# Block end moved into the passage between two stages of a perceiver layer; first two chunks taken in another way

## Chip, cores and metric

The kernel runs on one core of one Trainium2 chip. The metric is the device time of one execution in microseconds (us), as the median of several.

## What is computed

```python
x = x + xattn(layernorm(x), ctx, ...)      # x (128, 32, 256), ctx (128, 257, 256)
x = x + attn(layernorm(x), A, Bp, Cp, Dp, Wg, bg, gamma, beta)
x = x + ffn(layernorm(x), fast_b, w_fc, w_proj, u, v, gate)

def attn(x, ...):                          # gate, linear scan over the 32 tokens, layer norm
    xg = x * sigmoid(x @ Wg.T + bg)
    s = einsum('bdn,dnm->bdm', s, A) + xt[..., None] * Bp       # per token t
    y = einsum('bdn,dn->bd', s, Cp) + Dp * xt                   # per token t
    y = y + xg
    return (y - mean(y)) * rsqrt(var(y) + 1e-5) * gamma + beta

def ffn(x, ...):
    h = bitlinear(x, w_fc) + gate * (x @ v.T @ fast_b.T @ u.T)  # 256 -> 1024
    r = maximum(h, 0.0)
    return bitlinear(r * r, w_proj)                             # 1024 -> 256
```

`bitlinear` rounds the weights to -1, 0, 1 with a scale per row.

## The kernel before

The 4096 tokens are 32 groups of 128 (4 batches of 32 tokens). **The first block** runs cross attention and the gate of the second stage group by group, and writes the gated tokens to DRAM (`gated_tokens`). The scan over 32 tokens is a product with a Toeplitz matrix per channel: `scan_load` brings the gated tokens back by channel quarter, 16 scan blocks (`scan_block`, 4 for each of 4 pieces of 8 groups) are multiplied into a ring of six PSUM banks, ScalarE copies each (`y_block`), and SyncE stores the pieces to DRAM (`scan_quarters`). `y_load(c)` reads them back by token, a chunk `c` of 4 groups at a time. There are 8 chunks, and two buffers for `y` (`y_in`, `y_second`). The weights of the last stage are rounded by VectorE (`ternary`) and turned by TensorE (`weight_turn`, 11 turns, copied by `weight_copy`).

For each chunk the layer norm of `y` is added to `resid` and the next layer norm taken from that: `y_sums`, `y_moments` (VectorE), `deviation_y`, `lower_y` (GpSimd: a power for 1/deviation, two small products for `shift_y`), `norm_y` (ScalarE, two halves), `times_gamma` (GpSimd, two halves), `add_y` (VectorE, gives x2), `x_sums`, `x_moments` (VectorE), `deviation_x`, `lower_x` (GpSimd), `norm_x` (ScalarE, two halves, gives `xn`). Chunk 0 is done in the first block, on VectorE, apart from the two powers.

**The last block** is the feed-forward stage. For each chunk TensorE turns `xn` (`turn_in`), ScalarE and VectorE split it into two parts (`split_hi`, `split_lo`: `xn_hi`, `xn_lo`), TensorE makes the low-rank product (`low_rank`; `low_rank_hi` and `low_rank_parts` give `lr_parts`). Then come 8 tiles `m`: `hidden(c, m)` (4 matmuls and a fifth that needs `lr_parts` at tile 0), relu (ScalarE), `square` (VectorE), `square_hi` (ScalarE, one tile later), `square_lo` (GpSimd), and `project(c, m)`, three tiles behind `hidden`. Every engine works through its queue in the order of the loops `for c`, `for m`, which is written out by hand: the work for the chunks ahead is hung on tiles by conditions on `c` and `m`. `hidden` of a tile waits for the `square` of the tile two before it. `low_rank(c + 1)` stands at tile 7, `turn_in(c + 1)` at tile 4, `add_y(c + 2)` at tile 7, all with the same numbers in each chunk. Each block ends for all engines together.

In the first block SyncE's queue ends thus (before):

```python
sp.wait_ge(gated_stored[0], 16 * (GROUPS // 2))
scan_load(sp, GROUPS - 2, 1)
sp.wait_ge(scan_copied, BLOCKS)
store_half(sp, 0)
store_half(sp, 1)
sp.wait_ge(first_stored[0], 16 * NB)
y_load(sp, 0)
step(GROUPS + 1, 0, ())          # stores the gated tokens of group 31
```

## Time and profile before

| | |
|---|---|
| median of 3 runs | 539.46 us (538.26 to 541.32) |
| profiled execution | 538.2 us, of which the span of the trace is 536.0 us |
| mean granted TensorE clock | 0.977 of full speed |
| busy share of the span | TensorE 89%, VectorE 78%, ScalarE 67%, GpSimd 64% |
| scan blocks of the first block | 338.1 to 366.9 us of the span |
| end of the first block | 370.6 us |
| last stage | 370.9 to 536.0 us |
| stretches of 19.00 us, one for each chunk | from 394.4 to 508.4 us |

The trace is of one execution; times in it count from its start. A busy share is an average over stages with different limits, so what counts is which wait ends last in a stage. PE is TensorE, DVE VectorE, ACT ScalarE, POOL GpSimd, and SPq SyncE's queue. A row of a timeline merges neighbouring instructions of one kind (x4); in brackets stands the idle time of the engine before it, and what ended it.

### The profile page before, as it was taken

The numbers are of one execution on the slowest core, as the hardware profiler recorded it, in microseconds if no ns is written. First come the engines' busy times: TensorE is split into PE (matmuls) and PEld (weight loads), VectorE is DVE, ScalarE is ACT, GpSimd is POOL, SyncE is SP. The second block draws the span as 40 slices with busy tenths as digits, with TensorE's granted clock in tenths as the row PEclk, the third lists the DMA queues.
The fourth block names the chain that finished last, engine by engine and source line by source line (L and its number), as shares of the span: only waits on it lengthen the run. The fifth ranks groups of instructions, "written<-read, shape, count | busy, mean of one in ns | idle before, by whom it ended". The sixth has DMA issues, their size and how long they took to land. (4 is left out here: it accounts for less than half of the span.)

```text
span 536.0 us, 13439 instructions
## 1 busy us (share of the span) xinstructions
PE 479.5 (89%) x4310; PEld 402.3 (75%) x4310; DVE 419.3 (78%) x1159; ACT 359.2 (67%) x854; POOL 343.7 (64%) x444
## 2 busy tenths in 40 slices
PE   3397899999999999999999978947799999999996
PEld 2275687878887877687787867836588888888885
DVE  1488988888888999999998875375677987988654
ACT  2565578676776767677676767645578768768753
POOL 2377767676775757756756654502578878888653
PEclk9789899999999999999999999988899999999999
DMA  6634355756484564555555668385203033021102
GB/s 213 191 117 153 118 164 161 218 161 215 141 235 135 179 167 133 198 145 137 197 140 144 194 200 175 67 205 180 90 1 80 1 80 79 27 55 39 41 1 78
DMA packets 77972, 70.38 MB, mean 131 GB/s; under 512 B 40000, under 2 KB 60752, under 8 KB 77392
## 3 DMA queue, kind: packets, MB, share of 16 engines
q1 hardware_dynamic: 77904, 69.54, 45.5%
q8 instruction: 35, 0.57, 0.5%
q14 instruction: 33, 0.27, 0.1%
HBM read 56.87 MB, written 12.65 MB: 130 GB/s over the span
## 5 line engine op out<-in xcount | busy, mean ns | idle before, releaser
L1668 POOL TENSOR_TENSOR sq_lo<-scan_x,sq_hi 128x512 fp32r<-128x512 f32 x63 | 82.7, 1312 | 33.4 <-ACT sq_hi L1640 33.4
L718 PE MATMUL turn_ps<-ident,ctxn 128*128 128x128 f32 x512 | 71.2, 284 | 4.3 <-DMA ctxn<-in_ctx 4.3
L718 PEld LDWEIGHTS turn_ps<-ident,ctxn 128*128 128x128 f32 x512 | 59.0, 145 | 18.2 <-issue 13.6
L946 ACT COPY ctxT<-turn_ps 128x512 f32<-128x512 f32 x128 | 68.1, 582 | 5.4 <-PE turn_ps L718 5.4
L1632 ACT ACTIVATE relu<-fc_ps,fc_square 128x512 f32<-128x512 f32 x64 | 43.8, 684 | 31.3 <-PE fc_ps L1566 31.2
L1134 POOL TENSOR_TENSOR hc_lo<-hc_probT,hc_hi 128x256 fp32r<-128x256 f32 x32 | 23.3, 729 | 64.0 <-ACT hc_hi L953 64.0
L1710 DVE SCALAR_TENSOR_TENSOR scan_x<-fc_ps,relu 128x512 f32<-128x512 f32 x64 | 43.8, 684 | 26.2 <-ACT relu L1632 25.7
L1562 PE MATMUL fc_ps<-xn_hi,fc_T 128*128 128x512 f32 x128 | 52.1, 407 | 2.1 <-DVE scan_x L1710 2.1
L1120 POOL TENSOR_TENSOR rstd<-ve,neg_half 128x1 f32<-128x1 f32 x64 | 35.2, 549 | 25.6 <-DVE ve L1353 15.6
L1562 PE MATMUL fc_ps<-xn_lo,fc_T 128*128 128x512 f32 x128 | 51.1, 400 | 0.0
L1126 POOL TENSOR_TENSOR proj_in<-proj_in,below 128x512 f32<-128x512 f32 x31 | 49.2, 1587 | 0.0
L1579 PEld LDWEIGHTS proj_ps<-proj_T,sq_hi 128*128 128x128 f32 x252 | 38.4, 189 | 5.1
L780 PE MATMUL att_ps<-ctxn,hc_probT 128*32 128x256 f32 x512 | 35.8, 399 | 5.9 <-ACT hc_probT L961 5.9
L1020 ACT ACTIVATE prob<-score_ps,neg_max 128x257 f32<-128x257 f32 x32 | 15.3, 477 | 37.5 <-DVE neg_max L1398 37.5
L1579 PE MATMUL proj_ps<-proj_T,sq_lo 128*128 128x256 f32 x252 | 40.0, 281 | 0.3 <-POOL sq_lo L1668 0.3
L1579 PE MATMUL proj_ps<-proj_T,sq_hi 128*128 128x256 f32 x252 | 40.0, 281 | 0.0
L1640 ACT CAST sq_hi<-scan_x 128x512 fp32r<-128x512 f32 x64 | 39.1, 611 | 1.2 <-DVE scan_x L1710 1.2
L822 PE MATMUL score_ps<-ctxT,hcwT 128*32 128x257 f32 x512 | 34.4, 386 | 2.9 <-ACT ctxT L946 2.4
L828 PE MATMUL gate_ps<-wgT,zT 128*128 128x256 f32 x124 | 35.0, 405 | 0.0
L1579 PEld LDWEIGHTS proj_ps<-proj_T,sq_lo 128*128 128x128 f32 x252 | 34.1, 189 | 0.5 <-POOL sq_lo L1668 0.5
L828 PEld LDWEIGHTS gate_ps<-wgT,zT 128*128 128x128 f32 x124 | 21.0, 189 | 14.0 <-issue 12.4
L978 ACT ACTIVATE z<-resid,nmr,rstd 128x256 f32<-128x256 f32 x31 | 18.6, 601 | 18.6 <-DVE nmr L1360 18.6
(227 smaller groups left out, 1398.8 us busy)
## 6 DMA issues: line engine op xcount, KB each, us to landing
ctxn<-in_ctx SPq DMA_DIRECT2D x32, 1024.0 KB, 5.5
resid<-in_x SPq DMA_DIRECT2D x32, 128.0 KB, 5.2
ctx_end<-in_ctx SPq DMA_DIRECT2D x32, 128.0 KB
gated_tokens<-gated SPq DMA_DIRECT2D x32, 128.0 KB, 6.2
...
```

The source lines that it names most:

```text
L718: mm = pe.transpose(turn_ps[b % 2][:, (c * JT + t) * P:(c * JT + t + 1) * P], ctxn[p][:, b, t, c * P:(c + 1) * P], ident[:, :])
L780: mm = pe.matmul(att_ps[b * L:(b + 1) * L, 0:D], hc_probT[p][:, 1, t, b * L:(b + 1) * L], ctxn[o][:, b, t, :], start=(t == 0), stop=(t == ...
L828: mm = pe.matmul(gate_ps[:, 0:D], zT[:, c, :], wgT[:, c, :], start=(c == 0), stop=(c == KD - 1))
L946: act.copy(ctxT[:, b, :, 0:J - 1], turn_ps[b % 2][:, :].rearrange("p (k j) -> p k j", k=KD)).then_inc(ctxT_copied, 1)
L1120: pool.tensor_tensor(dst, src, neg_half[:, 0:1], ALU.pow).then_inc(made, 1)
L1126: pool.tensor_tensor(v_next[:, :, :, :], a_sb[:, :, :].rearrange("p k (n m) -> p k m n", n=N), state.unsqueeze(2).broadcast_to([P, KD, N, N]),
L1562: pe.matmul(fc_ps[m % 2][:, :], fc_T[:, k, m * P:(m + 1) * P], part[:, c, k, :], start=(k == 0 and i == 0), stop=False)
L1579: mm = pe.matmul(proj_ps[c % 2][r // 2][:, (r % 2) * D:(r % 2 + 1) * D], part[:, m, r * P:(r + 1) * P], proj_T[:, m, :], start=(m == 0 and ...
L1632: act.activation(relu[m % 2], fc_ps[m % 2][:, :], ACT.Relu, scale=fc_square[:, m:m + 1]).then_inc(relu_done, 1)
L1640: act.copy(sq_hi[:, m, :], sq[m % SQ]).then_inc(sq_hi_done, 1)
L1668: pool.tensor_tensor(sq_lo[:, m, :], sq[m % SQ], sq_hi[:, m, :].bitcast(F32), ALU.subtract).then_inc(sq_lo_done, 1)
L1710: dve.scalar_tensor_tensor(out=sq[m % SQ], in0=fc_ps[m % 2][:, :], scalar=0.0, in1=relu[m % 2], op0=ALU.max, op1=ALU.mult).then_inc(sq_don ...
```

## The change

The block end moves from behind the weight turns and chunk 0's layer norms to right behind `y_load(0)` and the seven turns that need no rounded `w_proj`. The last 8 scan blocks, the four turns of `w_proj`, chunk 0's layer norms and the rest of SyncE's transfers now stand in the last block.

- Chunk 0 goes by halves of two groups (`first_y`, `first_x`, `first_deviations`, `turn_first`). Chunk 1 is centred, multiplied by gamma and added by VectorE alone (`second_centre`, `second_add`), instead of by ScalarE, GpSimd and VectorE.
- The last group's gate (`make_z`, `turn_z`, `sum_gate`, `tanh_gate`) comes two to three scan blocks earlier, and its store between the two `store_half`. The scan loads of groups 30 and 31 and `y_load(1)` follow behind the block end, then the stores of pieces 1 to 3, with `y_load(2)` ahead of the last of them.
- In chunks 0 to 2 of the last stage the work for the chunks ahead hangs on other tiles. From chunk 3 on all is as before, and in chunk 2 most of it.
- The rings of `sq_hi` and `sq_lo` have 6 tiles instead of 8, `xn_hi` and `xn_lo` 2 chunks instead of 8, since the buffers of the first part are kept longer.

`whole_chunks(c)` is `c + 1` for `c > 0`, else 0: it counts chunk 0 as two.

```diff
@@ SyncE, end of the first block
-                sp.wait_ge(gated_stored[0], 16 * (GROUPS // 2))
-                scan_load(sp, GROUPS - 2, 1)
                 sp.wait_ge(scan_copied, BLOCKS)
                 store_half(sp, 0)
+                step(GROUPS + 1, 0, ())
                 store_half(sp, 1)
                 sp.wait_ge(first_stored[0], 16 * NB)
                 y_load(sp, 0)
-                step(GROUPS + 1, 0, ())
-                for i in range(1, PIECES - 1):
...
@@ SyncE, last block
+                for g in (GROUPS - 2, GROUPS - 1):
+                    sp.wait_ge(gated_stored[g % 2], 16 * (GROUPS // 2))
+                    scan_load(sp, g, 1)
+                sp.wait_ge(first_stored[1], 16 * NB)
+                y_load(sp, 1)
+                for i in range(1, PIECES):
+                    sp.wait_ge(scan_copied, (i + 1) * BLOCKS)
+                    if i == PIECES - 1:
+                        load_y(2)
+                    store_piece(sp, i)
@@ TensorE, end of the first block
-                for n in range(6):
+                for n in range(4):
                     scan_block(n)
                 turn_z(GROUPS - 1)
-                for n in range(6, 8):
+                scan_block(4)
+                sum_gate(GROUPS - 1)
+                for n in range(5, 8):
                     scan_block(n)
...
+                for turn in range(7):
                     weight_turn(turn)
@@ ScalarE, end of the first block
-                for n in range(4):
+                for n in range(2):
                     y_block(n)
                 make_z(GROUPS - 1)
+                for n in range(2, 4):
+                    y_block(n)
+                copy_zT(GROUPS - 1)
                 for n in range(4, 6):
                     y_block(n)
...
@@ TensorE, last block
-                turn_in(0)
+                for turn in range(7, 11):
+                    turn_proj(turn)
+                for n in range(2 * BLOCKS, PIECES * BLOCKS):
+                    last_scan(n)
+                turn_first()
                 low_rank(0)
                 for c in range(CHUNKS + 1):
                     for m in range(MT):
-                        if m == 7 and has(c, 1):
+                        if m == 0 and c in (1, 2):
+                            low_rank(c)
+                        if m == 7 and c >= 2 and has(c, 1):
                             low_rank(c + 1)
...
-                        if m == 4 and has(c, 1):
+                        if m == TURN[min(c, 2)] and has(c, 1):
                             turn_in(c + 1)
@@ ScalarE, last block (TURN, NORM_X = (6, 5, 4), ((5, 5), (3, 4), (2, 3)))
-                        if m == 5 and has(c, 1):
+                        if m == TURN[min(c, 2)] + 1 and has(c, 1):
                             split_hi(c + 1)
...
-                        if m in (2, 3) and has(c, 1):
-                            norm_x(act, c + 1, m - 2)
-                        if m in (4, 5) and has(c, 2):
-                            norm_y(act, c + 2, m - 4)
+                        for h in range(2):
+                            if m == NORM_X[min(c, 2)][h] and has(c, 1):
+                                norm_x(act, c + 1, h)
+                            if m == (6 if c == 0 else 4) + h and has(c, 2):
+                                norm_y(act, c + 2, h)
@@ GpSimd, last block
-                        if m == 1 and has(c, 1):
+                        if c == 1 and m in (0, 1):
+                            times_gamma(pool, 2, m)
+                        if m == (4, 2, 1)[min(c, 2)] and has(c, 1):
                             deviation_x(pool, c + 1)
                             lower_x(pool, c + 1)
-                        if m == 2 and has(c, 2):
+                        if m == (6, 3, 2)[min(c, 2)] and has(c, 2):
                             deviation_y(pool, c + 2)
                             lower_y(pool, c + 2)
-                        if m in (4, 6) and has(c, 2):
-                            times_gamma(pool, c + 2, m // 2 - 2)
+                        for h in range(2):
+                            if c >= 1 and m == (5 if c == 1 else 4) + 2 * h and has(c, 2):
+                                times_gamma(pool, c + 2, h)
                         if tile(c, m) < CHUNKS * MT - 1:
                             square_lo(c, m)
@@ VectorE, last block
+                first_y(dve)
+                first_x(dve)
+                y_sums(dve, 1, range(CH))
...
+                y_moments(dve, 1)
                 low_rank_parts(0)
+                second_centre(dve)
...
                         if has(c):
                             square(c, m)
-                        if c == 0 and m == 0:
-                            add_y(dve, 1)
-                        if m == 0 and has(c, 1):
+                        if c == 0 and m < 2:
+                            second_add(dve, m)
+                        if c in (1, 2) and m == 0:
+                            add_y(dve, c + 1)
+                        if m == (2, 1, 0)[min(c, 2)] and has(c, 1):
                             x_sums(dve, c + 1)
-                        if m == 1 and has(c, 1):
+                        if m == (3, 1, 1)[min(c, 2)] and has(c, 1):
                             x_moments(dve, c + 1)
-                        if m in (1, 2) and has(c, 2):
-                            y_sums(dve, c + 2, half(m - 1))
-                        if m == 2 and has(c, 2):
+                        for h in range(2):
+                            if m == (4, 2, 1)[min(c, 2)] + h and has(c, 2):
+                                y_sums(dve, c + 2, half(h))
+                        if m == (5, 3, 2)[min(c, 2)] and has(c, 2):
                             y_moments(dve, c + 2)
...
-                        if m == 7 and has(c, 2):
+                        if m == 7 and c >= 2 and has(c, 2):
                             add_y(dve, c + 2)
```

Two of the new functions. What `first_x` leaves out here is, for each half, the addition of two groups to `resid`, their sums, moments and `ve_x`; `first_y` does the like for `y`, then centres it and multiplies it by gamma:

```python
def first_x(dve):
    for h in range(2):
        dve.wait_ge(centred, h + 1)
        dve.wait_ge(rstd_y_done, h + 1)
...
    for h in range(2):
        dve.wait_ge(rstd_x_done, h + 1)
        for r in half(h):
            ins = dve.tensor_scalar(xn[:, r, :], res(0, r), mv_x[:, r, 0:1], rstd_x[:, r:r + 1],
                                    ALU.subtract, ALU.mult)
        ins.then_inc(xn_done, 1)

def second_add(dve, h):
    dve.wait_ge(centred, 2 + h + 1)
    dve.wait_ge(rstd_y_done, whole_chunks(2))
    for r in half(h):
        ins = dve.scalar_tensor_tensor(out=res(1, r), in0=y_second[:, r, :], scalar=rstd_y[:, r:r + 1],
                                       in1=res(1, r), op0=ALU.mult, op1=ALU.add)
    if h == 1:
        ins.then_inc(x2_done, 1)
```

## Rows read from the trace of the kernel before

**Rows 1.** Stretch, length; busy us PE, PEld, DVE, ACT, POOL; granted clock; DMA share, GB/s.

```profile
394.40:413.40 19.00, 18.84 (x117) 16.74 (x117) 16.07 (x35) 14.73 (x28) 15.69 (x16) 1.00 0.14 38
```

**Rows 2.** Timeline of SyncE's queue: start, duration, operation, count, idle before.

```profile
342.30 2.99 SPq L183 DMA_DIRECT2D scan_x<-gated_tokens  x4
...
345.34 6.64 SPq L574 DMA_DIRECT2D scan_quarters<-ctxn  x8
...
352.39 2.61 SPq L206 DMA_DIRECT2D y_in<-scan_quarters  x4
...
357.77 2.25 SPq L183 DMA_DIRECT2D scan_x<-gated_tokens  x4
...
360.06 2.09 SPq L206 DMA_DIRECT2D below<-scan_quarters  x4
```

**Rows 3.** Timeline of VectorE, 346 to 372 us.

```profile
348.92 0.42 DVE L1437 SCALAR_TENSOR_TENSOR gated<-gate_ps,z 128x256 f32<-128x256 f32 x1 [1.55 <-ACT gate_ps L1062]
...
357.45 1.41 DVE L220 BATCH_NORM_STATS2 bn_y<-y_in 128x6 f32<-128x256 f32 x4 [2.78 <-DMA y_in<-scan_quarters]
...
359.38 1.66 DVE L241 SCALAR_TENSOR_TENSOR y_in<-y_in,mv_y,gamma_all 128x256 f32<-128x256 f32 x4
...
361.08 1.67 DVE L250 SCALAR_TENSOR_TENSOR resid<-y_in,rstd_y,resid 128x256 f32<-128x256 f32 x4
...
366.45 0.75 DVE L220 BATCH_NORM_STATS2 bn_y<-below 128x6 f32<-128x256 f32 x2 [1.64 <-DMA below<-scan_quarters]
...
367.12 1.37 DVE L306 TENSOR_SCALAR xn<-resid,mv_x,rstd_x 128x256 f32<-128x256 f32 x4
```

**Rows 4.** Timeline of TensorE, with ScalarE's last copy of the first block.

```profile
361.66 3.37 PE L864 MATMUL turn_ps<-toeplitz,scan_x 128*32 128x128 f32 x61 [7.36 <-DMA scan_x<-gated_tokens]
...
370.23 0.37 ACT L1078 COPY proj_scale_all<-gate_ps 128x256 f32<-128x256 f32 x1 [0.31 <-PE gate_ps L909]
...
374.56 0.52 PE L1554 MATMUL xt_ps<-xn_hi,low_in 128*128 128x512 f32 x1 [2.58 <-DVE xn_lo L1694]
...
377.86 0.65 PE L1566 MATMUL fc_ps<-lr_parts,low_out 128*128 128x512 f32 x1
...
394.45 0.40 PE L1562 MATMUL fc_ps<-xn_hi,fc_T 128*128 128x512 f32 x1
...
395.61 0.63 PE L1579 MATMUL proj_ps<-proj_T,sq_hi 128*128 128x256 f32 x4
...
396.56 0.40 PE L1562 MATMUL fc_ps<-xn_hi,fc_T 128*128 128x512 f32 x1
```

**Rows 5.** Costliest groups: count, busy us, mean ns, idle us before, releaser.

```profile
L1668 POOL TENSOR_TENSOR sq_lo<-scan_x,sq_hi 128x512 fp32r<-128x512 f32 x63 | 82.7, 1312 | 33.4 <-ACT sq_hi L1640 33.4
...
L1632 ACT ACTIVATE relu<-fc_ps,fc_square 128x512 f32<-128x512 f32 x64 | 43.8, 684 | 31.3 <-PE fc_ps L1566 31.2
...
L1640 ACT CAST sq_hi<-scan_x 128x512 fp32r<-128x512 f32 x64 | 39.1, 611 | 1.2 <-DVE scan_x L1710 1.2
```

**Rows 6.** Timelines of VectorE, ScalarE and GpSimd in the last stage's first chunk.

```profile
379.88 1.22 DVE L281 TENSOR_TENSOR resid<-below,resid 128x1024 f32<-128x1024 f32 x1
...
386.49 1.01 POOL L323 TENSOR_TENSOR rstd_y<-ve_y,neg_half 128x4 f32<-128x4 f32 x1
...
387.85 0.20 POOL L260 TENSOR_TENSOR shift_y<-neg_mean_y,rstd_y 128x4 f32<-128x4 f32 x1
...
389.33 1.10 ACT L266 ACTIVATE y_in<-y_in,shift_y,rstd_y 128x256 f32<-128x256 f32 x2
...
391.41 1.29 DVE L1694 TENSOR_TENSOR xn_lo<-xt_ps,xn_hi 128x512 fp32r<-128x512 f32 x2 [1.76 <-ACT xn_hi L1620]
...
395.27 0.75 DVE L1702 SCALAR_TENSOR_TENSOR lr_parts<-lr_hi,minus_lo,xt_ps 128x512 fp32r<-128x512 f32 x1 [0.51 <-ACT lr_hi L1626]
...
395.87 1.30 POOL L274 TENSOR_TENSOR y_in<-y_in,gamma_all 128x512 f32<-128x512 f32 x1
...
397.21 2.30 DVE L281 TENSOR_TENSOR resid<-y_in,resid 128x1024 f32<-128x1024 f32 x1
```

More of the change, by code:

```diff
@@ L1451, in _ @@
                         ternary(dve, part, MT + k, proj_temp, 2, MT + 2 * k + h)
-                y_sums(dve, 0, range(CH))
-                y_moments(dve, 0)
-                centre_first(dve)
-                add_first(dve)
-                x_sums(dve, 0)
-                x_moments(dve, 0)
-                y_sums(dve, 1, half(0))
-                norm_first(dve)
-                y_sums(dve, 1, half(1))
-                y_moments(dve, 1)
-        early.close()
         with ExitStack() as three:
-            xn_hi, xn_lo = (sb(n, [P, CHUNKS, KD, TOK], F32R, scope=three) for n in ("xn_hi", "xn_lo"))
+            xn_hi, xn_lo = (sb(n, [P, 2, KD, TOK], F32R, scope=three) for n in ("xn_hi", "xn_lo"))
             lr_hi = sb("lr_hi", [P, TOK], F32R, scope=three)
```

298 lines of the change are left out of this document (175 added, 123 removed).

## The prediction

> **What bounds the kernel now.** I read the page first, then busy time by stretch, then the timelines of the passage (340 to 397 us), engine by engine, and last the SyncE queue's own timeline. In the stretches the reader is to see that from the second chunk of the last stage on, TensorE is busy 18.84 of every 19.00 us (the row shown is the first of six such stretches, up to 508.4, equal to 0.01 us) [rows 1]. TensorE has no slack there: an idle microsecond of TensorE in that stage is never won back, and a microsecond by which the stage starts earlier is kept. So the change is worth the earlier start less the TensorE idle time that it adds.
>
> The start is set by a chain through SyncE and VectorE. SyncE issues four scan loads (2.99 us), eight stores of the first piece (6.64 us) and four loads of chunk 0's `y` from 352.39 [rows 2]; VectorE starts on that chunk at 357.45, makes x2 and its sums, and then stands 1.64 us at `y_sums(1)` for the transfer of chunk 1, with the finished `rstd_x` behind it [rows 3]. TensorE waits 7.36 us for group 31's scan load [rows 4]; ScalarE's last weight copy ends at 370.60, the block ends, and `low_rank(0)` starts at 374.56 [rows 4].
>
> **The earlier start.** Of the queue: `store_half(0)` needs four copied scan blocks. The gate's `make_z` now stands ahead of the third, so I put the fourth copy's end at 342.55, and the stores start there instead of at 345.34, the four scan loads being gone from in front. The last gate moves two scan blocks forward: `turn_z` after block 4 and `sum_gate` one block later give `gated` at 346.1 instead of 348.92 [rows 3], 2.8 us earlier. Its store now stands in SyncE's queue between the halves: four issues of 0.83 us (6.64/8) end at 345.9, the store goes at 346.6, the second half ends at 350.4, and `y_load(0)` starts at 350.45, 1.9 us earlier. From start of issue to first use it took 5.06 us (352.39 to 357.45) [rows 2, 3]: chunk 0 is there at 355.5.
>
> The block end comes when SyncE has issued that load (353.0); the last copy of seven weight turns ends near 352.7 by the same pace. A block end cost 0.3 us (370.60 to the next instruction near 370.9), so the third block starts at 353.4 and hides under the transfer. After it SyncE issues scan loads of groups 30 and 31 (2.25 us each) and `y_load(1)` (2.09 us): 353.4 to 360.4. Group 31's load ends its issue at 358.3, and TensorE could start 1.6 us after such an issue's end (360.02 to 361.66) [rows 2, 4], so scan block 12 starts at 359.9. Four proj turns and blocks 8 to 11 fill TensorE until then (2.7 and 3.5 us), and block 15 is copied at 364.2. That is just when chunk 0 needs TensorE: no wait, no gain left over either.
>
> VectorE, chunk 0 by halves, from 355.5: sums, moments and `ve_y` 1.93 us (357.45 to 359.38) plus 0.3 for the doubled dependencies; centring 1.66; adding 1.67; x sums and moments 2.0 plus 0.3; that is 7.9. First half of `xn` 0.7 (half of 1.37); second half held by its `rstd_x` to 8.75, end 9.45. Then `y_sums(1)` 1.45 and `xn_lo` in two halves 1.3 in all [rows 3, 6]: 12.25. `low_rank(0)` starts at 367.8 against 374.56: **6.8 us earlier**. Bounds: 8.4 if the load lands as soon after its last issue as issue times near 0.5 us allow; 4.5 if `y_load(1)` lands as late relative to its issue as now (360.06 to 366.45, 6.4 us) [rows 2, 3] and 1.5 us more, since two whole-piece stores, not one, are now issued right behind it.
>
> **What chunks 0 to 2 lose.** Time is counted from the start of the last matmul of `hidden(0,0)` (377.86 before). Before, `hidden(1,0)` started 18.7 us later (396.56) [rows 4]. Prices: relu 0.68, `sq_hi` 0.61, `sq_lo` 1.31 [rows 5], `rstd` 1.01 and to the end of `shift` 1.56, a half of a norm 1.10, `xn_hi` about 1.05 (two casts of the form of `sq_hi`, overlapping a little), `xn_lo` 1.29, `lr_parts` 0.75 after an `lr_hi` that it waited for, gamma 1.30, `add_y` 1.22 with a quiet GpSimd and 2.30 beside it [rows 6]; A `hidden` is 1.16 (394.45 to 395.61) and a `project` 0.95 (to 396.56) [rows 4].
>
> The old wait goes: `add_y` (1.22) and `x_sums` sat ahead of `square(0,1)`, for which `hidden(0,3)` waited; it is part of the about 3.5 us by which those 18.7 exceed the seven `hidden`, five `project` and 1.8 us of turn and low rank that the stretch holds. With `second_centre` (1.66) and two half additions (0.83 each) instead, TensorE idles 1.0 and 0.35 us in tiles 2 and 3.
>
> A longer one comes at tiles 6 and 7. `norm_x` of both halves now stands in ScalarE's tile 5. `shift_x(1)` is ready at 11.6, the norms end at 13.8, and TensorE, free at 12.35, idles 1.5 us before `turn_in(1)`. Behind the norms ScalarE does relu and `sq_hi(0,5)` (to 15.05). GpSimd's queue holds `sq_lo(0,5)` ahead of `deviation_y(2)`, and ScalarE's very next instruction is `norm_y(2,0)`: it waits 1.31 + 1.56 us, to 18.0, works to 19.15, and only then comes `split_hi(1)` (20.15) and VectorE's `split_lo` (21.45). TensorE finished `project(0,4)` at 17.0 and **idles 4.5 us** at `low_rank(1)`. That puts `hidden(1,0)` at 22.45, 3.7 us more than before. As `low_rank(1)` stands directly ahead of it, `lr_parts(1)` is late too (24.0): 0.65 us of idle time.
>
> The third: `add_y(2)` is now in VectorE's tile (1,0) and waits for the second `times_gamma(2)`, which GpSimd has in tile (1,1) behind `square_lo(1,0)`. That one waits for `sq_hi(1,0)`, which ScalarE does after relu(1,1). Counted out: `square(1,0)` ends 25.9, `sq_hi(1,0)` 27.9, `sq_lo(1,0)` 29.75, gamma 31.05, `add_y` 32.3, `square(1,1)` 33.0. Queued behind `add_y` is that square, for which `hidden(1,3)` waits from 29.45: **3.65 us idle**, and 0.55 more one tile on because sums and moments of chunk 2 follow. The passage from chunk 1 to 2 has the same late `low_rank`, milder: 0.15 at `turn_in(2)`, 1.0 at `low_rank(2)`, 0.75 at `lr_parts(2)`. In chunk 2 `add_y(3)` and `x_sums(3)` both precede `square(2,1)`: 0.8, and 1.6 at `turn_in(3)`, which follows from them.
>
> So 3.7 + 0.65 + 3.65 + 0.55 + 1.9 + 2.4 = 12.8 us of added idle time. The clock: before, TensorE's nearly idle 2.6 us ahead of 374.56 were followed by matmuls of 0.65 us against 0.40 (1.2 instead of 2.4 GHz) [rows 4], whereas the stretch of [rows 1] has a granted clock of 1.00 throughout. The idle times of 4.5 and 3.65 are longer than that one, so I count them as followed by a slow stretch, about 0.95 and 0.65 us beyond what other waits hide; 0 is the lower bound, and 3 (both wholly exposed) the upper.
>
> The Trainium skill (TensorE: Matmul & The Clock Gate, "What's actually happening") says that the throttled state is the default and activity releases it; the trace agrees (0.65 against 0.40 us), and it speaks against this change. By it the sum keeps 1.6; if the clock stayed up it would lose that.
>
> The six-deep `sq_hi`/`sq_lo` rings cost nothing: `project` runs three tiles behind, so the slot has been free for three. Two buffers of `xn_hi`/`xn_lo` neither, as the writer comes at least five tiles after the last reader. If a square waited there, it would be 1 tile (2.1 us) per chunk. The moved stores of pieces 1 to 3 and `y_load(2)` (now near 366, used after 380) lie under work.
>
> **Sum.** -6.8 + 12.8 + 1.6 = +7.6; added idle times counted one after another tend to overlap in part (a queue that waits lets the others catch up), for which I take off 1.1: **+6.5 us**. The profiled execution took 538.2 (span 536.0 plus 2.2 around it), so 544.7. The median shown, 539.46, is 1.3 above that execution. I forecast 544.7.
>
> **Rivals.**
> A. The waits do not bite (faster). One mechanism: GpSimd reaches `deviation_y(2)` and the second gamma before ScalarE and VectorE ask, so the 4.5 and 3.65 us are hidden. Then +6.5 - 8.15 - 1.6 = -3.25: 535.0. It decides once more than 6 us of my idle time is absent. For it: before, `norm_y` and `add_y` stood so close behind their GpSimd work and cost nothing. Against: both waits run through queue order, not speed. Chance 0.12.
> B. They bite in half: some 3.5 us less idle time, or a start 8.4 us earlier and a clock that stays up: +1 to +3, near 540.5. Chance 0.22.
> C. My forecast, 541.5 to 548. Chance 0.51.
> D. The transfers collide: `y_load(1)` and the scan loads, right ahead of two stores of 1 MB, land late, and the start gains only 3 to 4 us: +10, 548.5. For it: the issue of scan loads already stretched from 2.25 to 2.99 us beside other transfers [rows 2]. Chance 0.15.
>
> What this kernel's measurement can tell from no change is about 0.5%, 2.7 us. Faster: A less its edge, 0.12. Within: 0.16 (most of B). Slower: 0.72 (part of B, C, D). The range leaves out most of A and the upper part of D: 538.0 to 549.5; the forecast's own is 541.5 to 548.
>
> **What would show it.** `low_rank(0)` near 368; block end near 353.4; the bn_y of chunk 0 near 355.5; ScalarE idle about 3 us before an ACT on `y_in` some 15 us into the stage, released by `shift_y`; TensorE idle over 3 us at the second `low_rank`; VectorE idle about 5 us before the first 128x1024 addition, released by GpSimd; TensorE idle over 3 us soon after; granted clock below 1.00 after each; 19.0 us per chunk from the fourth on. The prediction is wrong if either long wait is missing, or if the start is over 9 us earlier.

## The result, and the profile after

The changed kernel takes **545.91 us** (median of 4 runs, 544.82 to 546.5); the kernel before took 539.2 us beside it (538.26 to 541.32). The ratio is **1.0117**, 95% interval 1.0082 to 1.0151: slower, by more than the 0.5% that can be told from no change.

The profiled execution took 545.99 us, its span is 544.0, 8.0 more than before. That has to be split first. The part of the first block that both kernels share ends with a row that both have, the last `nmr`. It stands at 340.36 in the trace before and 1.3 us later after; in the traces below it stands anywhere from 340.33 to 343.26, whatever the kernel. So I count from that row. Milestones on that scale, in us:

| | before | after | forecast |
|---|---|---|---|
| last `nmr` to `low_rank(0)` | 34.20 | 27.84 | 27.4 |
| `low_rank(0)` to `low_rank(3)` | 56.96 | 69.65 | 70.3 |
| `low_rank(3)` to the end | 104.48 | 104.85 | 104.5 |

-6.36 + 12.69 + 0.37 = +6.70, and the medians differ by 6.7; the remaining 1.3 of the two spans is the shared part. The passage gave nearly what was expected of it (6.36 us for 6.8), and chunks 0 to 2 took it back twice.

First SyncE's queue after the change (start, duration, operation, count); its counterparts are [rows 2]:

```profile
343.80 2.58 SPq L632 DMA_DIRECT2D scan_quarters<-ctxn  x4
...
348.05 0.34 SPq L720 DMA_DIRECT2D gated_tokens<-gated  x1
...
348.43 2.79 SPq L632 DMA_DIRECT2D scan_quarters<-ctxn  x4
...
351.27 3.04 SPq L214 DMA_DIRECT2D y_in<-scan_quarters  x4
...
354.72 4.46 SPq L184 DMA_DIRECT2D scan_x<-gated_tokens  x8
...
359.23 2.08 SPq L214 DMA_DIRECT2D below<-scan_quarters  x4
```

The gated store stands between the two half stores, `y_load(0)` is issued at 351.27, which is 9.6 us behind the last `nmr` (12.0 before), and the block end falls between its issue's end (354.31) and the scan loads at 354.72.

VectorE, ScalarE and TensorE through the passage, to be read against [rows 3, 4]:

```profile
341.66 0.21 DVE L1396 TENSOR_SCALAR nmr<-mv,rstd 128x1 f32<-128x1 f32 x1 [0.75 <-POOL rstd L1158]
...
353.05 0.37 ACT L1120 COPY proj_scale_all<-gate_ps 128x256 f32<-128x256 f32 x1 [0.31 <-PE gate_ps L962]
...
354.92 1.07 PE L1581 MATMUL proj_ps<-ident,proj_in 128*128 128x128 f32 x8 [1.91 <-PEq L396]
...
356.70 0.75 DVE L249 BATCH_NORM_STATS2 bn_y<-y_in 128x6 f32<-128x256 f32 x2 [3.35 <-DMA y_in<-scan_quarters]
...
360.56 0.87 DVE L269 SCALAR_TENSOR_TENSOR resid<-y_in,rstd_y,resid 128x256 f32<-128x256 f32 x2
...
365.68 0.74 DVE L285 TENSOR_SCALAR xn<-resid,mv_x,rstd_x 128x256 f32<-128x256 f32 x2 [0.27 <-POOL rstd_x L316]
...
366.33 1.40 DVE L228 BATCH_NORM_STATS2 bn_y<-below 128x6 f32<-128x256 f32 x4
...
366.77 1.07 PE L1601 MATMUL xt_ps<-ident,xn 128*128 128x128 f32 x8 [0.81 <-ACT scan_x L653]
...
369.50 0.60 PE L1620 MATMUL xt_ps<-xn_hi,low_in 128*128 128x512 f32 x1 [1.65 <-DVE xn_lo L1824]
...
372.88 0.57 PE L1632 MATMUL fc_ps<-lr_parts,low_out 128*128 128x512 f32 x1
```

`bn_y` of chunk 0 runs at 356.70; the row on `below` (chunk 1) at 366.33 shows no wait for a transfer, where [rows 3] have 1.64 us. `low_rank(0)` is at 369.50. The last ahead of it are ScalarE's copy of a scan block (0.81 us of TensorE's time at 366.77) and `xn_lo` (1.65).

One row of the kernel before shows what stood ahead of its turn:

```profile
370.92 1.06 PE L1545 MATMUL xt_ps<-ident,xn 128*128 128x128 f32 x8 [0.72 <-PEq L338]
```

There `xn` of chunk 0 was ready at 368.49 (367.12 + 1.37, [rows 3]), 28.13 us behind the last `nmr`, and was turned only behind the block end, 2.43 us later. After the change it is ready at 366.42, 24.76 us behind `nmr`, and turned 0.35 us later. So 3.4 of the 6.36 us are an earlier `xn`, 2.1 are the block end, with the weight turns ahead of it, that no longer stands between `xn` and its turn, and 0.9 the way from there to `low_rank(0)` (2.73 us for 3.64).

The two long waits, at the second `low_rank` and at `hidden(1,3)`, with what ends them; in [rows 6] the rows of `norm_y` and `add_y` of that chunk have no wait, and `xn_lo` has 1.76 us:

```profile
386.17 1.09 PE L1611 MATMUL xt_ps<-ident,xn 128*128 128x128 f32 x8 [1.00 <-ACT xn L372]
...
390.12 1.09 ACT L331 ACTIVATE y_in<-y_in,shift_y,rstd_y 128x256 f32<-128x256 f32 x2 [2.92 <-POOL shift_y L325]
...
392.20 1.29 DVE L1779 TENSOR_TENSOR xn_lo<-xt_ps,xn_hi 128x512 fp32r<-128x512 f32 x2 [4.79 <-ACT xn_hi L1694]
...
393.63 0.76 PE L1620 MATMUL xt_ps<-xn_hi,low_in 128*128 128x512 f32 x1 [4.25 <-DVE xn_lo L1779]
...
396.33 0.75 DVE L1787 SCALAR_TENSOR_TENSOR lr_parts<-lr_hi,minus_lo,xt_ps 128x512 fp32r<-128x512 f32 x1 [2.25 <-ACT lr_hi L1700]
...
402.69 1.26 POOL L339 TENSOR_TENSOR y_in<-y_in,gamma_all 128x512 f32<-128x512 f32 x1
...
403.98 1.23 DVE L346 TENSOR_TENSOR resid<-y_in,resid 128x1024 f32<-128x1024 f32 x1 [4.90 <-POOL y_in L339]
...
405.86 0.51 PE L1628 MATMUL fc_ps<-xn_hi,fc_T 128*128 128x512 f32 x1 [3.02 <-DVE scan_x L1795]
```

Read from below: TensorE stands 4.25 us for `xn_lo`; VectorE 4.79 us for `xn_hi`; ScalarE makes `xn_hi` behind `norm_y(2, 0)`, for which it stood 2.92 us until GpSimd had `shift_y`. Then VectorE stands 4.90 us for GpSimd's second product with gamma, and TensorE 3.02 us for the `square` queued behind the addition.

TensorE's clock in the stretches (length; busy us of PE, PEld, DVE, ACT, POOL; granted clock; DMA share; GB/s), the last one to be read against [rows 1]:

```profile
389.00:393.60 4.60, 0.38 (x4) 0.17 (x2) 1.40 (x3) 3.48 (x7) 1.19 (x4) 1.00 0.00 0
...
393.60:398.00 4.40, 4.37 (x14) 3.30 (x15) 1.23 (x2) 1.56 (x4) 1.03 (x1) 0.61 0.02 4
...
402.80:405.80 3.00, 0.04 (x1) 0.00 (x0) 1.82 (x3) 0.00 (x0) 1.15 (x1) 1.00 0.00 0
...
405.80:410.00 4.20, 4.14 (x16) 3.66 (x17) 4.13 (x16) 2.50 (x5) 3.28 (x5) 0.67 0.00 0
...
440.60:459.60 19.00, 18.89 (x117) 16.74 (x116) 16.10 (x34) 14.69 (x28) 15.52 (x17) 1.00 0.23 56
```

The clock is 1.00 while TensorE stands, and 0.61 and 0.67 in the 4 us after it starts again: part of each of these stretches runs at the level of 1.2 GHz (0.76 us for the first matmul of 128x512 behind the stop; at 2.4 GHz such a first one takes 0.47, in e1). From the fourth chunk on TensorE is busy 18.89 of 19.00 us.

Over the whole of `low_rank(0)` to `low_rank(3)` TensorE was busy 53.79 of 56.96 us before and 58.34 of 69.65 after, with 312 matmuls in both: 8.1 us more idle, and 4.6 us more busy with the same work.

### The profile page after: what moved, and what is told of

It reads as the page before. It is cut to its first block and busy times, and to the rows that moved or that the text cites. A ratio compares the mean times of both kernels' runs of the same rounds, so it can differ in the third digit from the quotient of the medians.

```text
span 544.0 us, 13440 instructions
## 1 busy us (share of the span) xinstructions
PE 484.1 (89%) x4310; PEld 405.0 (74%) x4310; DVE 422.1 (78%) x1168; ACT 358.4 (66%) x850; POOL 341.3 (63%) x442
## 5 line engine op out<-in xcount | busy, mean ns | idle before, releaser
L1628 PEld LDWEIGHTS fc_ps<-xn_hi,fc_T 128*128 128x128 f32 x128 | 24.9, 195 | 8.8 <-DVE scan_x L1795 5.2
```

The lines of the kernel that those rows point to most:

```text
L1628: pe.matmul(fc_ps[m % 2][:, :], fc_T[:, k, m * P:(m + 1) * P], part[:, c % 2, k, :], start=(k == 0 and i == 0), stop=False)
```

## Experiments

All ratios are against runs of the kernel before on the same chip (its medians there: 538.17 to 539.33 us). "0 to 3" is the time from `low_rank(0)` to `low_rank(3)`; the column ahead of it starts at the last `nmr`. Both are read from each kernel's trace, as is the length of a chunk from the fourth on.

| kernel | to `low_rank(0)` | 0 to 3 | later chunks | median | ratio (95%) |
|---|---|---|---|---|---|
| before | 34.20 | 56.96 | 19.00 | 539.2 | 1 |
| after | 27.84 | 69.65 | 19.08 | 545.91 | 1.0117 (1.0082 to 1.0151) |
| e1_norm_behind_split | 27.62 | 64.86 | 19.08 | 542.09 | 1.0078 (1.0053 to 1.0104) |
| e2_gamma_early | 27.78 | 66.32 | 19.08 | 543.21 | 1.0096 (1.0061 to 1.0131) |
| e3_both | 27.64 | 62.80 | 19.08 | 539.21 | 0.9999 (0.9977 to 1.0021) |
| e4_filler | 28.29 | 68.80 | 19.08 | 545.27 | 1.0128 (1.0091 to 1.0165) |
| e5_best_order | 28.20 | 60.67 | 20.5 | 542.55 | 1.0076 (1.0051 to 1.0101) |
| e6_order_alone | 33.44 | 69.63 | 19.00 | 551.66 | 1.0263 (1.0216 to 1.031) |
| e7_gate_late | 27.19 | 69.44 | 19.08 | 546.01 | 1.0144 (1.0101 to 1.0188) |
| e8_add_later | 27.67 | 70.44 | 19.08 | 547.14 | 1.0161 (1.0125 to 1.0197) |
| e9_chunk0_only | 27.53 | 60.43 | 19.08 | 536.84 | 0.9964 (0.9947 to 0.998) |
| e10_chunk0_gate_late | 27.25 | 60.39 | 19.08 | 535.72 | 0.9944 (0.9926 to 0.9962) |
| e11_buffers_alone | 33.77 | 56.18 | 19.00 | 539.33 | 1.001 (0.9996 to 1.0023) |
| e12_add_spread | 27.95 | 60.47 | 19.08 | 536.74 | 0.9953 (0.9937 to 0.9968) |

**e1, the first wait alone.** `norm_y(2)` behind the split of chunk 1 in ScalarE's queue.

```diff
@@ ScalarE, last block
-                            if m == (6 if c == 0 else 4) + h and has(c, 2):
+                            if (c, m) == ((0, 7), (1, 0))[h]:
+                                norm_y(act, 2, h)
+                            if c >= 1 and m == 4 + h and has(c, 2):
                                 norm_y(act, c + 2, h)
```

> The changed kernel with the two halves of norm_y(2) moved in ScalarE's queue behind split_hi(1): the first to tile (0,7), the second to tile (1,0). Queue-order theory: the 4.25 us for which TensorE waits at low_rank(1) come from ScalarE waiting 2.9 us for shift_y ahead of split_hi(1). That wait falls below 0.6 us, the slow stretch behind it goes, hidden(1,0)'s fifth matmul starts about 4.5 us earlier, and the time falls by about 4.2 us, to 541.7. The wait for gamma in tile (1,1) stays at 3 us or a little more. Rival (the chain of x is late by itself: norm_x, turn_in and split are too close together): low_rank(1) still waits over 3 us and the time stays within 1 us of 545.9.

```profile
387.76 0.47 PE L1620 MATMUL xt_ps<-xn_hi,low_in 128*128 128x512 f32 x1 [0.46 <-DVE xn_lo L1781]
...
388.05 1.09 ACT L331 ACTIVATE y_in<-y_in,shift_y,rstd_y 128x256 f32<-128x256 f32 x2 [0.46 <-POOL shift_y L325]
...
397.31 1.23 DVE L346 TENSOR_TENSOR resid<-y_in,resid 128x1024 f32<-128x1024 f32 x1 [4.90 <-POOL y_in L339]
...
399.19 0.79 PE L1628 MATMUL fc_ps<-xn_hi,fc_T 128*128 128x512 f32 x1 [3.03 <-DVE scan_x L1797]
```

The 4.25 us at `low_rank(1)` are 0.46, and 0 to 3 is 4.8 us shorter. Some 0.7 of that is not the edit's: here the matmuls from `low_rank(0)` on ran at full clock, in the changed kernel's trace at the lower level (0.39 and 0.63 us each), and e7, which keeps the stop at `low_rank(1)` but ran at full clock there too, has chunk 0 in 23.39 us for 24.13. The median falls by 3.8 us, for 4.2 expected; the profiled execution, 539.8, is the fastest of ten. The second wait is untouched (4.90 and 3.03). ScalarE's order was the cause of the first: nothing became faster, `norm_y` only went to the other side of `xn_hi`.

**e2, the second wait alone.** Both products with gamma in GpSimd's tile (0,7).

```diff
@@ GpSimd, last block
-                        if c == 1 and m in (0, 1):
-                            times_gamma(pool, 2, m)
+                        if c == 0 and m == 7:
+                            times_gamma(pool, 2, 0)
+                            times_gamma(pool, 2, 1)
```

> The changed kernel with both times_gamma(2) moved in GpSimd's queue from tiles (1,0) and (1,1) to tile (0,7), ahead of square_lo(0,7). Queue-order theory: VectorE no longer waits 4.9 us ahead of add_y(2), TensorE's 3.0 us at hidden(1,3) go, and with them most of the slow stretch behind (about 1 us); add_y(2) may take 2.3 instead of 1.2 us beside GpSimd. Time down by 3 to 4 us, to 542.3. Low_rank(1) waits 4.25 us as before. Rival (VectorE is short of time in chunk 1 in any case): the wait turns up one tile later, and the time falls by under 1.5 us.

```profile
394.08 0.76 PE L1620 MATMUL xt_ps<-xn_hi,low_in 128*128 128x512 f32 x1 [4.26 <-DVE xn_lo L1780]
...
399.45 2.31 DVE L346 TENSOR_TENSOR resid<-y_in,resid 128x1024 f32<-128x1024 f32 x1
...
405.59 0.51 PE L1628 MATMUL fc_ps<-xn_hi,fc_T 128*128 128x512 f32 x1 [0.20 <-DVE scan_x L1796]
...
411.87 1.09 PE L1611 MATMUL xt_ps<-ident,xn 128*128 128x128 f32 x8 [1.77 <-ACT xn L372]
```

The add has no wait and `hidden(1,3)` none (the row at 405.59 is `hidden(1,4)`); 0 to 3 is 3.3 us shorter. The first wait stays (4.26), and 1.77 us appears at `turn_in(2)` (0.77 after).

**e3, both.** The two edits together, `norm_y(act, 2, h)` for both halves at tile (0,7).

```diff
@@ ScalarE, last block
-                            if m == (6 if c == 0 else 4) + h and has(c, 2):
+                            if c == 0 and m == 7:
+                                norm_y(act, 2, h)
+                            if c >= 1 and m == 4 + h and has(c, 2):
                                 norm_y(act, c + 2, h)
```

> The changed kernel with both halves of norm_y(2) behind split_hi(1) in tile (0,7) and both times_gamma(2) in tile (0,7). If the two waits are separate and their costs add: about 7.2 us less than the changed kernel, 538.7, no more than half a us from the kernel before; lr_parts(1) then waits for two norms, 1 to 1.7 us. Rival (they are one backlog, and removing one moves it to the other): 541 or more.

6.85 us less from 0 to 3, and a ratio of 0.9999: two instructions moved in two queues give back the whole loss. It is 1.3 us less than the two single gains added (4.8 + 3.3). Some 0.7 of that is the clock at `low_rank(0)`, which was low here and not in e1; for the rest, waits of 1.56 at `lr_parts` and 1.79 at `turn_in(2)` now bind.

**e4, the clock.** Matmuls of 128x512 whose products nothing reads fill TensorE in the two waits, so that it is never idle for long; the waits themselves stay.

```diff
@@ TensorE, last block
+                def fill(count):
...
+                        if (c, m) == (1, 0):
+                            fill(19)
+                        if (c, m) == (1, 3):
+                            fill(13)
```

> The changed kernel with 19 extra 128x512 matmuls ahead of low_rank(1) and 13 ahead of hidden(1,3), into a PSUM bank of chunk 1's projection that is not yet in use; they add work and change no result. They fill TensorE's two long idle times. Clock theory: the granted clock stays at 1.00 behind both, hidden(1,0)'s fifth matmul comes 1.0 us earlier, the project that follows hidden(1,4) 1.1 us earlier, and the time falls by about 2 us, to 543.9. Rival (the slow matmuls are hidden by waits that end later anyway, or the extra work runs over): no change or up to 1 us more.

```profile
389.30:394.00 4.70, 4.70 (x24) 3.72 (x22) 1.39 (x3) 3.46 (x7) 1.29 (x4) 1.00 0.00 0
...
394.00:398.00 4.00, 3.48 (x19) 2.70 (x19) 1.31 (x3) 2.04 (x5) 1.05 (x1) 1.00 0.00 0
...
402.00:406.00 4.00, 3.98 (x19) 2.96 (x18) 2.44 (x5) 0.72 (x2) 1.52 (x2) 1.00 0.00 0
...
406.00:410.00 4.00, 3.72 (x23) 3.16 (x22) 3.90 (x15) 2.33 (x5) 3.70 (x5) 1.00 0.00 0
```

The clock stays at 1.00 in all four stretches, where the changed kernel had 0.61 and 0.67. Still 0 to 3 is only 0.85 us shorter, and the time does not fall by the 2 us expected: the median is 0.6 us lower and the ratio 1.0128 for 1.0117, within the noise. Where TensorE is not slow, it waits instead: 0.52 for `lr_parts`, 0.28 for `scan_x`, 1.79 at `turn_in(2)` (0.77 after).

**e6, the order alone.** The kernel before, with only the tiles of chunks 0 to 2 renumbered as in the change; passage, chunk 0, VectorE's part in chunk 1 and buffers as before.

```diff
@@ TensorE, last block (of the kernel before; the other engines' conditions likewise)
-                        if m == 7 and has(c, 1):
+                        if m == 0 and c in (1, 2):
+                            low_rank(c)
+                        if m == 7 and c >= 2 and has(c, 1):
                             low_rank(c + 1)
...
-                        if m == 4 and has(c, 1):
+                        if m == TURN[min(c, 2)] and has(c, 1):
                             turn_in(c + 1)
```

> The kernel before with only the changed order of tiles in chunks 0 to 2 (turn_in, low_rank, norm_x, norm_y, deviations, gammas, add_y, sums); block end, transfers, gate, chunk 0 and the way in which chunk 1 is added are those of before. Queue-order theory: the order costs what it cost in the changed kernel, about 12 us with its slow stretches: 551 us (549 to 553), with ScalarE waiting about 3 us for shift_y and VectorE about 5 us for gamma. Rival (the waits come from the new passage, through the later chunk 1 or the later transfers): within 4 us of 539.2.

```profile
398.93 0.76 PE L1555 MATMUL xt_ps<-xn_hi,low_in 128*128 128x512 f32 x1 [4.29 <-DVE xn_lo L1703]
...
411.67 0.79 PE L1563 MATMUL fc_ps<-xn_hi,fc_T 128*128 128x512 f32 x1 [2.69 <-DVE scan_x L1719]
```

The slowest of all: the same 4.29 and 2.69 us, and 0 to 3 is 69.63 us, as in the changed kernel (69.65). The loss is the order's. From `nmr` to `low_rank(0)` the new passage is worth 33.44 - 27.84 = 5.6 us.

**e7, the last gate and its transfer in their old place**, in all three queues.

```diff
@@ SyncE
                 store_half(sp, 0)
-                step(GROUPS + 1, 0, ())
                 store_half(sp, 1)
...
                 y_load(sp, 0)
+                step(GROUPS + 1, 0, ())
@@ TensorE (ScalarE's copies likewise)
-                for n in range(4):
+                for n in range(6):
                     scan_block(n)
                 turn_z(GROUPS - 1)
-                scan_block(4)
-                sum_gate(GROUPS - 1)
-                for n in range(5, 8):
+                for n in range(6, 8):
                     scan_block(n)
+                sum_gate(GROUPS - 1)
```

> The changed kernel with the last gate in its old place among the scan blocks and its store behind y_load(0) again. The first block then ends 1.5 to 2.8 us later, while y_load(0) itself is issued up to 0.5 us earlier, since no store stands between the halves. Theory (the gate's store and the weight turns bound the block end, and group 31's scan load the last scan blocks): 1 to 2.5 us more than the changed kernel, 547.5. Rival (chunk 0's y alone sets low_rank(0)): same or 0.5 us less.

Nothing is lost: 27.19 us to `low_rank(0)` for 27.84, and the time is the same within the noise (1.0144 for 1.0117, the intervals overlap). The 1 to 2.5 us that I expected to lose were wrong. The gate is not what `low_rank(0)` waits for; in the changed kernel TensorE reaches the scan blocks of the last groups (358.18 and after) without any wait for their load.

**e8, the addition a tile later** in VectorE's queue.

```diff
@@ VectorE, last block
-                        if c in (1, 2) and m == 0:
+                        if (c, m) in ((1, 1), (2, 0)):
                             add_y(dve, c + 1)
```

> The changed kernel with add_y(2) one tile later in VectorE's queue, behind square(1,1). Queue-order theory: hidden(1,3) starts without a wait near 402.8, but add_y(2) still waits for gamma until 404, and with sums and moments behind it square(1,2) comes near 408; hidden(1,4) waits over 3 us instead. The time falls by 0 to 1.2 us only, to about 545.2. Rival (only the place of the addition ahead of square(1,1) costs): 3 to 4 us less, 542.

```profile
404.15 2.30 DVE L346 TENSOR_TENSOR resid<-y_in,resid 128x1024 f32<-128x1024 f32 x1 [2.84 <-POOL y_in L339]
...
406.48 1.41 DVE L353 BATCH_NORM_STATS2 bn_x<-resid 128x6 f32<-128x256 f32 x4
...
409.18 0.79 PE L1628 MATMUL fc_ps<-xn_hi,fc_T 128*128 128x512 f32 x1 [4.12 <-DVE scan_x L1795]
```

The wait only moves a tile on, and grows: TensorE stands 4.12 us at `hidden(1,4)`. VectorE waits less (2.84 us), but now `sq_lo` runs on GpSimd beside the addition, which takes 2.30 us for 1.23, and the sums follow it without an eviction between. The place of the waiter is no cure; the place of what it waits for is (e2).

**e5, an order thought out anew** for all chunks: `turn_in` at tile 5, `low_rank` at tile 7, `add_y(c + 2)` at tile 0 of the next chunk, GpSimd's work as early as it fits.

```diff
-            TURN, NORM_X = (6, 5, 4), ((5, 5), (3, 4), (2, 3))
+            TURN, NORM_X, NORM_Y = (5, 5, 5), ((4, 4), (3, 4), (3, 4)), ((6, 7), (5, 6))
@@ TensorE (ScalarE and VectorE likewise)
-                        if m == 0 and c in (1, 2):
-                            low_rank(c)
-                        if m == 7 and c >= 2 and has(c, 1):
+                        if m == 7 and has(c, 1):
                             low_rank(c + 1)
@@ VectorE
-                        if c in (1, 2) and m == 0:
+                        if c >= 1 and m == 0 and has(c, 1):
                             add_y(dve, c + 1)
...
```

> The changed kernel's passage (block end, chunk 0 by halves, last gate, transfers, chunk 1 added by VectorE) with another order of the tiles: low_rank(c+1) at tile 7 and turn_in at tile 5 in all chunks, norm_x at 4,4 and then 3,4, norm_y two tiles behind deviation_y, gammas at 7,7 and then 6,7, add_y(c+1) at tile 0. If the loss is only in the order of chunks 0 to 2 and the earlier start is real and kept: low_rank(0) to low_rank(3) takes about 57 us as in the kernel before (it took 69.7 in the changed one), and the time is 533 us (530.5 to 536), below both kernels. Rival (the passage's gain is lost elsewhere, or the steady chunks get longer than 19.0 us by the new order): 537 us or more.

This missed. Chunk 0 goes well, 18.43 us from `low_rank(0)` to `low_rank(1)`, which stands at tile 7 as before (18.96). But chunk 1 took 21.66 us and the later ones 20.5 to 20.6 (the last 19.92): between `turn_in` at tile 5 and `low_rank` at tile 7 lies one tile less of TensorE work than before, and TensorE stands 1.1 us for `xn_lo` at each `low_rank` (1.10 at 430.60), the greater part of the 1.5 us. Against the changed kernel chunks 0 to 2 gained 9.0 us and the later ones lost 5.3; the time is 542.55, not the 533 expected.

**e9, e10, an own order for chunk 0 alone.** e5's order in chunk 0 (`low_rank` at tile 7 throughout), that of the kernel before from chunk 1 on, all in the changed kernel's passage; e10 has the late gate of e7 besides.

```diff
-            TURN, NORM_X = (6, 5, 4), ((5, 5), (3, 4), (2, 3))
+            TURN, NORM_X, NORM_Y = (5, 4, 4), ((4, 4), (2, 3), (2, 3)), ((6, 7), (4, 5))
@@ GpSimd
-                        if c == 1 and m in (0, 1):
-                            times_gamma(pool, 2, m)
...
+                            if m == ((7, 7), (4, 6))[min(c, 1)][h] and has(c, 2):
                                 times_gamma(pool, c + 2, h)
@@ VectorE
-                        if c in (1, 2) and m == 0:
-                            add_y(dve, c + 1)
+                        if c == 1 and m == 0:
+                            add_y(dve, 2)
...
-                        if m == 7 and c >= 2 and has(c, 2):
+                        if m == 7 and c >= 1 and has(c, 2):
                             add_y(dve, c + 2)
...
```

> The changed kernel's passage (block end in the middle of it, chunk 0 by halves, its order of transfers), but among the eight tiles of hidden only chunk 0 keeps an order of its own, the one that ran in the kernel with a better order (turn_in of chunk 1 at tiles 5 on, its low_rank at tile 7, the norm of y of chunk 2 at tiles 6 and 7); from chunk 1 on the order is that of the kernel before. Theory (the lost time all lies in the order by which chunks 0 to 2 were worked, and the 20.5 us per chunk of the other order come from its turn_in and low_rank standing too close): the passage keeps its 27.7 us from the last nmr to low_rank(0); low_rank(0) to (1) 18.4 us as there, (1) to (2) about 20.2 us, (2) to (3) 19.1 us, so 57.7 us for the three where the changed kernel has 69.65 and the kernel before 56.96; time about 534.3 us (532 to 536.5), ratio to the kernel before about 0.991. Rival (chunks 1 and 2 also lose in the old order, since gamma of chunk 2 and its add come behind chunk 0's late work on GpSimd and VectorE): waits of 2 us and more at low_rank(2) or hidden(1, m), 537 us or more, a ratio of 0.996 or above.

> The kernel with an order of its own for chunk 0 alone, and in it the store of gated and with it the last gate and its transfer in the place that the late-gate experiment gave them. Theory (the early gate brings nothing, as there): within 0.5 us of that kernel, between 0.7 us less and 0.3 us more; last nmr to low_rank(0) 27.2 us for 27.7. Rival (the earlier gate was worth its 2.8 us only where no later wait absorbs it): 2 us or more above that kernel, about 536.5 us.

The timeline of e9 at the place where it falls short:

```profile
386.39 0.47 PE L1620 MATMUL xt_ps<-xn_hi,low_in 128*128 128x512 f32 x1 [0.47 <-DVE xn_lo L1774]
...
391.29 2.55 POOL L339 TENSOR_TENSOR y_in<-y_in,gamma_all 128x512 f32<-128x512 f32 x2
...
393.87 2.29 DVE L346 TENSOR_TENSOR resid<-y_in,resid 128x1024 f32<-128x1024 f32 x1 [1.57 <-POOL y_in L339]
...
396.19 1.41 DVE L353 BATCH_NORM_STATS2 bn_x<-resid 128x6 f32<-128x256 f32 x4
...
398.24 0.57 PE L1628 MATMUL fc_ps<-xn_hi,fc_T 128*128 128x512 f32 x1 [2.20 <-DVE scan_x L1790]
```

Both beat the kernel before, by 0.4 and 0.6%, less than the 0.9% expected. Chunk 0 took the 18.5 us foreseen, chunk 2 19.07; chunk 1 took 22.83 instead of 20.2. There the addition waits 1.57 us for gamma, then takes 2.29, the sums 1.41 more, and TensorE stands 2.20 us for the `square` behind them (2.41 counted to the weight load ahead of that matmul); its clock was 0.57 in the 4 us that followed. So my theory held for chunk 0 and the steady chunks, and the rival for chunk 1. The late gate costs nothing here either: e10 is 1.1 us below e9 by the medians, a little more than the 0.7 expected at most, and the intervals overlap.

**e12, an eviction between the addition and the sums** of e10.

```diff
@@ VectorE (the sums and moments of y, GpSimd's deviation of y and first gamma of chunk 3 a tile later too)
-                        if m == (2, 0)[min(c, 1)] and has(c, 1):
+                        if m == (2, 1, 0)[min(c, 2)] and has(c, 1):
                             x_sums(dve, c + 1)
```

> The kernel with chunk 0's own order and the late gate, and in it one thing more in chunk 1: VectorE takes the sums of x of chunk 2 (four BATCH_NORM_STATS2, 1.41 us) at tile 1 and not right behind the add of chunk 2 at tile 0, so that an eviction comes between them; what hangs behind it (the sums of y of chunk 3 and their moments, GpSimd's deviations of y, the first of its two products with gamma) moves back by a tile. Theory (TensorE's 2.41 us wait for scan_x at hidden(1, m) near 398 us is the add's 1.57 us wait for gamma, the add at 2.29 us instead of 1.2 beside GpSimd, and these sums, in one row of VectorE work with no eviction in it): the wait falls by about 1.4 us to 1.0, TensorE's clock stays at 1.00 behind it (0.57 over 4 us there before, 1.7 us), low_rank(1) to (2) goes from 22.8 to about 19.8 us, time about 532.7 us (531.5 to 534.5), ratio about 0.989. Rival (the chain of chunk 2's norm is what is short there, so that what is put off at tile 1 comes back as a wait at turn_in(2) or low_rank(2)): 1 us or less is gained, 534.7 us or more.

```profile
396.33 2.29 DVE L346 TENSOR_TENSOR resid<-y_in,resid 128x1024 f32<-128x1024 f32 x1 [1.57 <-POOL y_in L339]
...
399.28 0.50 PE L1625 MATMUL fc_ps<-xn_hi,fc_T 128*128 128x512 f32 x1 [0.77 <-DVE scan_x L1787]
...
402.73 1.09 ACT L372 ACTIVATE xn<-resid,shift_x,rstd_x 128x256 f32<-128x256 f32 x2 [2.85 <-POOL shift_x L394]
...
405.95 1.09 PE L1608 MATMUL xt_ps<-ident,xn 128*128 128x128 f32 x8 [1.23 <-ACT xn L372]
```

The wait fell to 0.77 us (0.98 counted as the 2.41 was) and the clock stayed at 1.00, as the theory said, and nothing was gained: ScalarE now stands 2.85 us for `shift_x`, `turn_in(2)` waits 1.23, and the next chunk takes 20.10 us. Chunks 1 and 2 together took 42.82 us for 41.88 in e10; 0 to 3 looks alike only because chunk 0 took 17.65 for 18.51, its first matmuls at full clock here and not there. The rival held. What is short in chunk 1 is the chain from gamma through add, sums and deviation to `norm_x`, wherever VectorE's queue takes it.

**e11, the numbers of buffers alone,** in the kernel before.

```diff
-xn_hi, xn_lo [P, CHUNKS, KD, TOK]       sq_hi, sq_lo [P, MT, TOK]
+xn_hi, xn_lo [P, 2, KD, TOK]            sq_hi, sq_lo [P, PARTS, TOK]     (PARTS = 6)
```

> The kernel before with nothing changed but the numbers of buffers that the change raised for the squares (sq_hi, sq_lo) and for the normalised input (xn_hi, xn_lo). Theory (the 19.08 us per chunk of the changed kernel from the fourth chunk on, for 19.00 before, come from these buffers): 19.08 us per chunk here too, some 0.5 to 0.7 us more in all. Rival (they cost nothing, and the 0.08 us come from somewhere else): 19.00 us per chunk and the time of the kernel before within 0.3 us.

19.00 us per chunk and 1.001: the smaller rings cost nothing. The 0.78 us less from 0 to 3 than before (56.18 for 56.96) lie in chunk 0 (18.16 for 18.96) and are not the rings' but the clock's at `low_rank(0)`, behind the same wait of 2.58 us (before, then e11; the wait before is in [rows 4]):

```profile
374.88 0.63 PE L1554 MATMUL xt_ps<-xn_lo,low_in 128*128 128x512 f32 x1
```

```profile
376.78 0.47 PE L1555 MATMUL xt_ps<-xn_hi,low_in 128*128 128x512 f32 x1 [2.58 <-DVE xn_lo L1695]
...
377.10 0.39 PE L1555 MATMUL xt_ps<-xn_lo,low_in 128*128 128x512 f32 x1
```

The 0.08 us more per chunk come with the new passage, not with the new order (e6, 19.00) or the rings. They lie in no one place: in the chunk from 458.21 after, set against the one from 450.52 before, TensorE's starts are 0.04 us later 7 us behind `low_rank`, 0.05 after 11.5 us and 0.08 at the end. The 8 matmuls of a chunk on `lr_parts` take 395 ns each instead of 390, which is 0.04 us. What about the passage does it, stays open.

## Why the prediction came out right, and which of its steps did not

**TensorE as the bound of the last stage.** Held: what the first chunks lost stayed lost (6.7 us by the milestones and by the medians), and from the fourth chunk on each took 19.0 to 19.1 us.

**The earlier start, 6.8 us.** 6.36 measured between rows of each trace, 5.6 against e6. Counted from `nmr`, `y_load(0)` was issued 0.5 us earlier than I had it and its data used 5.43 us later, not 5.06, so chunk 0 began within 0.1 us of my figure. But "a chain through SyncE and VectorE" was only half of what set the old start: `xn` was ready 2.43 us before its turn, which the block end held, and 2.1 us of the gain are that. The block end cost more than my 0.3 us: ScalarE's last copy ended at 353.42 and SyncE's issue at 354.31, and the next instructions started at 354.72 and 354.92. Four proj turns took 3.26 us, not 2.7. So the scan blocks, not the load of group 31, were last: TensorE took them 358.18 to 365.97 without a DMA wait, and the copy behind them is what `turn_first` waited 0.81 us for. My "no wait there" was wrong, though it cost little: VectorE, which makes `xn_lo` next, stood 0.33 us for `xn_hi`. One reason for the gain was also wrong: the gate 2.8 us earlier brought nothing (e7). The rows leave SyncE's shorter queue ahead of `y_load(0)` (2.4 us), the halves of chunk 0 and the block end; no run separates these. Two sums were off without harm: the three issues add up to 360.0, not 360.4, and the lower bound of the start comes to 5.6 us by its own rows (358.3 + 6.4 + 1.5 + 1.45 + 1.3 = 368.95), not 4.5.

**The two long waits.** Their mechanism is shown, each by its own removal (e1, e2), and their place to 0.2 us: counted from the last matmul of `hidden(0,0)` at 372.88, `hidden(1,0)` started at 22.6 (forecast 22.45) and `hidden(1,3)` at 33.0 (33.1). Their sizes were 4.25 and 3.02 us for 4.5 and 3.65. The small waits of chunk 0 were over-counted: 0.42 us for 1.0 and 0.35 in tiles 2 and 3, 1.00 for 1.5 at `turn_in(1)`. In chunk 2 I had 0.8 and 1.6, the trace 0.56 and 0.75.

**The clock, 1.6 us, and the idle time, 12.8 us.** Mis-sized. The slow stretches came as forecast (0.61 and 0.67), but removing them gave 0.85 us in the trace and nothing beyond the noise in the time (e4): TensorE was slow while others were behind anyway. The step from "nearly idle 2.6 us" to a slow stretch behind it does not hold as a rule: behind the same 2.58 us TensorE ran at full clock in e6 and e11. And of the loss only 8.1 us are added idle time; 4.6 are the same matmuls taking longer, where I had 12.8 and 1.6. The Trainium skill (TensorE: Matmul & The Clock Gate, "What's actually happening") has the throttle released by activity; e4 agrees, with 1.00 where the fill ran and 0.61 where it did not.

**The rings cost nothing.** Right (e11), but something in the passage costs 0.08 us per chunk, 0.37 in all, which I had not.

**The sum.** +6.5 us against +6.7 is closer than the steps were. The start gave 0.4 us less and the later chunks 0.4 more than I had, the clock and the small waits were too high, and the 1.1 us taken off for overlap came from no row. That these errors cancel to 0.2 us is luck; the two waits and their place are not.

**The rivals.** A and B fell with the two waits. D (transfers collide; its +10 on 538.2 is 548.2, not 548.5) fell: `y_sums(1)` shows no DMA wait though `y_load(1)` took 2.08 us of issue right ahead of two stores. The one way to the other side was not that the waits would not bite but that the order could be another: the passage is worth its 6 us, and with chunk 0 in an order of its own the kernel is 0.4 to 0.6% faster (e9, e10).

## What to carry to other kernels

Where each engine works through a fixed queue, price a moved instruction by the wait that it inherits, not by its duration: `norm_y` at 1.1 us cost 4.25 us of TensorE, since a power on another engine stood ahead of it and two casts behind it. Put work that waits on a third engine behind what the bottleneck needs next; moving the waiter on by a tile moves the stall with it (e8), moving its producer forward removes it (e2). Tune the steady loop and the first pass apart: an order that is good for the first chunk cost 1.5 us in each later one (e5).

## What the runs showed besides

- The same add of 128x1024 takes 1.22 to 1.23 us where no `sq_lo` runs when it starts and 2.29 to 2.33 us where one does, in every kernel; `second_add` takes 0.87 us for two of its additions alone and 1.61 beside `sq_lo` (376.27 after). The Trainium skill (SBUF — State Buffer, "SBUF: two separate sides") tells of one port pair that VectorE with two SBUF inputs and a GpSimd operation that reads SBUF take as an exclusive lock; the traces agree, as the some 1.07 us more are a little less than what was left of a `sq_lo` of 1.29 that had started 0.05 to 0.09 us before.
- The part that both kernels share moved by up to 2.9 us between executions (last `nmr` at 340.33 to 343.26), nearly half of what this change was about. A milestone common to both traces takes it out; the spans alone do not.
- TensorE's clock was 0.61 after a stop of 4.25 us, 0.67 after 3.02 and 0.57 after 2.20 (e9), and 1.00 after stops of 0.77 and 1.23 (e12). The length of the stop does not decide it: over the 4 us from `low_rank(0)` on it was 0.57 before and 1.00 in e6 and e11, each behind 2.58 us, and 0.57 after and 1.00 in e1, e7 and e12, each behind some 1.65 us. With the lower level there chunk 0 took 0.7 to 0.9 us longer (18.96 for 18.16 in e11, 24.13 for 23.39 in e7, 18.51 in e10 for 17.65 in e12), so differences of that size between two traces need a look at this clock first.
